# Attention scores and their row maxima formed head by head in one fused instruction, with masked exponentials left unnormalised and small normalisation steps on GpSimd

### Which function is being tuned?

```python
# block 0: 12 heads of 32, weighted mask; adj holds 0 or a weight, 128 x 128 per graph
scores = einsum('bhqd,bhkd->bhqk', q, k) / sqrt(32) + beta * adj
scores = where(adj > 0, scores, -9e15)
out = softmax(scores) @ v
# block 1, two layers, directed graph convolution
u = u_left * triu(adj) + u_right * tril(adj, -1)    # from h, h @ W_left.T, h @ W_right.T
e = exp(u) * adj
attention = e / (sum(e) + 1e-10)
ctx = attention @ (h @ W_lin.T + b)
h = relu((ctx - mean) / (std(ctx, ddof=1) + 1e-3) * a + b)
# block 2, two layers
a = softmax(h @ h.T / sqrt(384)); delta = a * adj
attn = delta / (sum(delta) + 1e-10)
ctx = (attn * upper) @ hl + diag(attn) * hs + (attn * lower) @ hr
h = relu((ctx - mean) / sqrt(var(ctx) + 1e-12) * g + beta)
# block 3: 12 heads, adj as additive bias
a = softmax(q @ k.T * 384**-0.5 + adj)              # rows whose scores are all 0 give 0
out = (a @ v) @ Wo.T + bo
```

### What does the change do?

The scores are now taken head by head: twelve fused instructions on VectorE each add the edge term to 128 columns of PSUM, scale by a negative factor, write the result and leave its row minimum, which is the negated maximum. The edge terms are brought to the unscaled size of the scores for this (the adjacency by a GpSimd instruction before the last block, beta once at the start). The exponentials read the negated scores with scale -1. A score bank is now released by the fused instruction of its last head. In the graph convolutions the exponentials times adjacency go on without division; the row total enters where the context is normalised: in ScalarE's square (directed layers) and in GpSimd's small instructions. The variance's epsilon and the shift of each layer norm move from VectorE to GpSimd. The marks of the parts that VectorE no longer has are taken out of its list; the others keep their order.

```diff
+UNSCALED = {GAT: WS * WS * HD ** 0.5, GRAPHORMER: WS * WS * D ** 0.5}
...
-        return ["scored"] * HPC + (["sums"] * (C + 2) if layer == GRAPHORMER else [])
+        return ["scored"] * H + (["sums"] * (C + 2) if layer == GRAPHORMER else [])
...
-        return ["scored", "exped"]
+        return ["exped"]
...
-        return ["handed"] * 2 + ["soft"] if directed else ["handed"] * 3 + ["soft", "soft"]
+        return ["soft", "total"] if directed else ["soft", "total", "soft"]
...
-        return name not in ("flip", "send", "send_low", "finish", "aturn") and not (name == "context" and directed)
+        return name not in ("norm", "exp", "flip", "send", "send_low", "finish", "aturn") and not (name == "context" and directed)
...
-    return RELEASE[name], step, j if name == "scores" else 0
+    return RELEASE[name], step, HPC * (C - 1) + j if name == "scores" else 0
...
+                    if layer == DIG_B:
+                        nc.gpsimd.tensor_scalar(A[s][:, 0], A[s][:, 0], UNSCALED[GRAPHORMER], None,
+                                                ALU.mult).then_inc(done[s]["edged"], 1)
...
                 elif name == "stats":
 
-                    wait_for(pool, r, s, "handed", step, 2)
+                    wait_for(pool, r, s, "handed", step, 1)
+                    nc.gpsimd.tensor_scalar(VE[s][:, i:i + 1], MV[s][:, i, 1:2], 1e-5, None,
+                                            ALU.add).then_inc(done[s]["root"], 1)
+                    wait_for(pool, r, s, "root", step, 0)
                     nc.gpsimd.tensor_tensor(RS[s][:, i:i + 1], VE[s][:, i:i + 1], powers[:, 0, 0:1],
                                             ALU.pow).then_inc(done[s]["root"], 1)
+                    wait_for(pool, r, s, "root", step, 1)
+                    nc.gpsimd.tensor_scalar(NM[s][:, i:i + 1], RS[s][:, i:i + 1], MV[s][:, i, 0:1], -1.0, ALU.mult,
+                                            ALU.mult).then_inc(done[s]["shift"], 1)
                 elif name == "scores":
 
                     if i > 0:
                         wait_for(pool, r, s, "sums", ("scores", layer, i - 1), C + 1)
-                    wait_for(pool, r, s, "scored", step, HPC - 1)
                     for c in range(C):
                         some = slice(HPC * c, HPC * (c + 1))
+                        wait_for(pool, r, s, "scored", step, HPC * c + HPC - 1)
                         nc.gpsimd.tensor_tensor(PARTS[s][:, some], T[s][:, i, some, 0:P // 2], T[s][:, i, some, P // 2:P],
                                                 ALU.add).then_inc(done[s]["sums"], 1)
...
+                    if layer in (DIG_A, DIG_B):
+                        wait_for(pool, r, s, "total", ("soft", layer, None))
+                        nc.gpsimd.tensor_scalar(SR[s][:, i:i + 1], SD[s][:, i:i + 1], SD[s][:, i:i + 1], 1e-12, ALU.mult,
+                                                ALU.mult).then_inc(done[s]["root"], 1)
...
-                        nc.gpsimd.tensor_scalar(VE[s][:, i:i + 1], VE[s][:, i:i + 1], 1e-3, None,
-                                                ALU.add).then_inc(done[s]["root"], 1)
+                        nc.gpsimd.tensor_scalar(VE[s][:, i:i + 1], VE[s][:, i:i + 1], 1e-3, SD[s][:, i:i + 1], ALU.add,
+                                                ALU.mult).then_inc(done[s]["root"], 1)
...
                     else:
-                        nc.gpsimd.tensor_scalar(VE[s][:, i:i + 1], SS[s][:, i:i + 1], 1.0 / D, 1e-12, ALU.mult,
+                        wait_for(pool, r, s, "root", step, 0)
+                        nc.gpsimd.tensor_scalar(VE[s][:, i:i + 1], SS[s][:, i:i + 1], 1.0 / D, SR[s][:, i:i + 1], ALU.mult,
                                                 ALU.add).then_inc(done[s]["root"], 1)
-                        wait_for(pool, r, s, "root", step, 0)
+                        wait_for(pool, r, s, "root", step, 1)
                         nc.gpsimd.tensor_tensor(RS[s][:, i:i + 1], VE[s][:, i:i + 1], powers[:, 0, 0:1],
                                                 ALU.pow).then_inc(done[s]["root"], 1)
...
                 elif name == "context":
                     if layer in (DIR_A, DIR_B):
                         wait_filled(act, r, s, step)
-                        src = bank_of(r, s, step)[:, 0:D]
+                        wait_for(act, r, s, "total", ("soft", layer, None))
+                        nc.scalar.activation(SQUARED[s], bank_of(r, s, step)[:, 0:D], ACT.Square, scale=SR[s][:, i:i + 1],
+                                             accum_out=SS[s][:, i:i + 1]).then_inc(done[s]["squares"], 1)
                     else:
                         wait_for(act, r, s, "mixed", step)
-                        src = HN[s][:, i]
-                    nc.scalar.activation(SQUARED[s], src, ACT.Square,
-                                         accum_out=SS[s][:, i:i + 1]).then_inc(done[s]["squares"], 1)
+                        nc.scalar.activation(SQUARED[s], HN[s][:, i], ACT.Square,
+                                             accum_out=SS[s][:, i:i + 1]).then_inc(done[s]["squares"], 1)
                 elif name == "norm":
 
-                    wait_for(act, r, s, "shift", step)
+                    wait_for(act, r, s, "shift", ("stats", layer, i))
...
-                    wait_for(act, r, s, "scored", step)
+                    wait_for(act, r, s, "scored", ("scores", layer, g), HPC * c + HPC - 1)
                     if layer == GRAPHORMER:
                         wait_for(act, r, s, "sums", ("scores", layer, g), c)
                     for h in range(HPC * c, HPC * (c + 1)):
                         last = nc.scalar.activation(T[s][:, g, h], T[s][:, g, h], ACT.Exp, bias=MX[s][:, g, h:h + 1],
-                                                    accum_out=SM[s][:, g, h:h + 1])
+                                                    scale=-1.0, accum_out=SM[s][:, g, h:h + 1])
...
-                    hand_over(nc.vector.tensor_scalar(B0[s], a, 0.0, MASKED, ALU.is_le, ALU.mult), r, s, step, 0)
+                    hand_over(nc.vector.tensor_scalar(B0[s], a, 0.0, MASKED * UNSCALED[GAT], ALU.is_le, ALU.mult), r, s, step, 0)
...
                     hand_over(nc.vector.bn_stats(ST[s][:, i], X[s][:, i]), r, s, step, 0)
-                    hand_over(nc.vector.bn_aggr(MV[s][:, i], ST[s][:, i]), r, s, step, 1)
-                    nc.vector.tensor_scalar(VE[s][:, i:i + 1], MV[s][:, i, 1:2], 1e-5, None,
-                                            ALU.add).then_inc(done[s]["handed"], 1)
-                elif name == "norm":
-
-                    wait_for(v, r, s, "root", ("stats", layer, i))
-                    nc.vector.tensor_scalar(NM[s][:, i:i + 1], RS[s][:, i:i + 1], MV[s][:, i, 0:1], -1.0, ALU.mult,
-                                            ALU.mult).then_inc(done[s]["shift"], 1)
+                    nc.vector.bn_aggr(MV[s][:, i], ST[s][:, i]).then_inc(done[s]["handed"], 1)
...
                 elif name == "scores":
 
                     edge = B0[s] if layer == GAT else A[s]
-                    scale = (1.0 / HD ** 0.5 if layer == GAT else 1.0 / D ** 0.5) / (WS * WS)
-                    heads = T[s][:, i].rearrange("p (c h) k -> p c h k", h=HPC)
-                    for h in range(HPC):
-                        wait_filled(v, r, s, step, h)
-                        nc.vector.scalar_tensor_tensor(
-                            out=heads[:, :, h, :], in0=bank_of(r, s, step, h)[:, 0:D].rearrange("p (c k) -> p c k", c=C),
-                            scalar=scale, in1=edge[:, i, :].unsqueeze(1).broadcast_to((P, C, P)), op0=ALU.mult,
-                            op1=ALU.add).then_inc(done[s]["scored"], 1)
-                elif name == "exp":
-
-                    g, c = i
-                    some = slice(HPC * c, HPC * (c + 1))
-                    wait_for(v, r, s, "scored", ("scores", layer, g), HPC - 1)
-                    nc.vector.tensor_reduce(MX[s][:, g, some], T[s][:, g, some], AX_X, ALU.max,
-                                            negate=True).then_inc(done[s]["scored"], 1)
+                    if layer == GRAPHORMER:
+                        wait_for(v, r, s, "edged", ("aturn", DIG_B, None))
+                    for n in range(H):
+                        c, h = n // HPC, n % HPC
+                        if c == 0:
+                            wait_filled(v, r, s, step, h)
+                        nc.vector.tensor_tensor_reduce(
+                            T[s][:, i, n], bank_of(r, s, step, h)[:, c * P:(c + 1) * P], edge[:, i], scale=-1.0 / UNSCALED[layer],
+                            scalar=3.0e38, op0=ALU.add, op1=ALU.min,
+                            accum_out=MX[s][:, i, n:n + 1]).then_inc(done[s]["scored"], 1)
...
-                    hand_over(nc.vector.tensor_tensor(AM[s][:, i], AM[s][:, i], MX[s][:, i], ALU.min), r, s, step, 1)
+                    hand_over(nc.vector.scalar_tensor_tensor(out=AM[s][:, i], in0=AM[s][:, i], scalar=-1.0, in1=MX[s][:, i],
```

(48 more changed lines are left out.)

### Where does the old version spend its time?

The page is one execution under the profiler, slowest core; times in us unless marked ns, Lnnn a source line. Parts: engine busy times, 40 slices in busy tenths (PEclk is TensorE's granted clock), DMA queues, the critical chain, the costliest instruction groups (busy, mean ns, idle before and its releaser), DMA issues. The chain is left out here.

```text
span 2827.8 us, 85379 instructions
## 1 busy us (share of the span) xinstructions
PE 2684.8 (95%) x32384; PEld 2018.8 (71%) x32384; DVE 2458.8 (87%) x6758; ACT 1940.5 (69%) x6754; POOL 1410.7 (50%) x2331
## 2 busy tenths in 40 slices
PE   5789999999999999999999999999999999999996
PEld 4567777777777777777777777777777777777764
DVE  7878888889888888889889889888899889888885
ACT  7557676676677776676676776776776676766653
POOL 1745554554544554554554544554555544544553
PEclk9999999999999999999999999999999999999998
DMA  7322332233232332332233332333233233332320
GB/s 204 103 50 54 58 66 56 57 65 60 52 65 55 58 65 56 56 66 58 55 65 61 55 61 60 59 60 58 57 63 65 49 62 62 57 58 54 56 40 23
DMA packets 546322, 175.69 MB, mean 62 GB/s; under 512 B 513664, under 2 KB 545664, under 8 KB 545664
## 3 DMA queue, kind: packets, MB, share of 16 engines
q1 hardware_dynamic: 536704, 157.64, 30.2%
q10 hardware_dynamic: 9216, 12.59, 1.3%
HBM read 31.72 MB, written 12.58 MB: 16 GB/s over the span
## 5 line engine op out<-in xcount | busy, mean ns | idle before, releaser
L991 PE MATMUL bank<-w_hi,ht 128*128 128x384 f16 x3840 | 1041.9, 327 | 0.3 <-DVE t L920 0.3
L991 PE MATMUL bank<-ht,w_hi 128*128 128x128 f16 x9216 | 823.7, 220 | 41.7 <-DMA ht<-qk 34.0
L991 PEld LDWEIGHTS bank<-ht,w_hi 128*128 128x128 f16 x9216 | 722.7, 98 | 117.0 <-issue 66.9
L991 PE MATMUL bank<-ht,w_lo 128*128 128x128 f16 x4608 | 800.1, 220 | 0.0
L991 PE MATMUL bank<-w_lo,ht 128*128 128x384 f16 x1920 | 627.5, 327 | 0.0
L729 ACT ACTIVATE t<-t,few 128x128 f32<-128x128 f32 x1536 | 595.9, 398 | 7.7 <-POOL qk L602 1.9
L991 PEld LDWEIGHTS bank<-w_hi,ht 128*128 128x128 f16 x3840 | 379.4, 99 | 229.8 <-issue 3.5
L991 PEld LDWEIGHTS bank<-ht,w_lo 128*128 128x128 f16 x4608 | 453.7, 98 | 0.0
L588 POOL TENSOR_TENSOR h<-h,row 128x384 f32<-128x384 f32 x256 | 258.2, 1009 | 173.7 <-DVE h L970 173.6
L593 POOL TENSOR_TENSOR few<-few,powers 128x1 f32<-128x1 f32 x256 | 141.5, 553 | 380.8 <-DVE few L828 380.5
L720 ACT ACTIVATE qk<-bank 128x256 f16<-128x256 f32 x576 | 210.1, 377 | 167.5 <-PE bank L991 167.4
(11 more groups left out here) (123 smaller groups left out, 5398.8 us busy)
## 6 DMA issues: line engine op xcount, KB each, us to landing
x<-in_x_dram SPq DMA_DIRECT2D x64, 192.0 KB, 2.3
out_dram<-h ACTq DMA_DIRECT2D x64, 192.0 KB, 1.9
ht<-qk SPq DMA_TRANSPOSE x384, 2.8
w_hi<-in_weights_dram SPq DMA_DIRECT2D x9, 576.0 KB, 5.0
w_lo<-in_weights_dram SPq DMA_DIRECT2D x8, 576.0 KB, 5.3
adj<-in_adj_dram SPq DMA_DIRECT2D x64, 64.0 KB, 2.2
row<-in_rows_dram SPq DMA_DIRECT2D x1, 1920.0 KB, 9.7
row<-in_rows_dram SPq DMA_DIRECT2D x1, 1536.0 KB, 10.9
```

Of the source, the lines that this page charges most:

```text
L991: m = nc.tensor.matmul(out, a, b, start=(first and n == 0), stop=(last and n == 3 * len(left) - 1))
```

### What were the times without the change?

| what | value |
|---|---|
| median time of three runs | 2837.81 us |
| span of the profiled execution | 2827.8 us |
| time of the fastest and slowest run | 2836.07, 2843.9 us |
| TensorE (PE) busy | 2684.8 us, 95% |
| TensorE weight loads (PEld) | 2018.8 us, 71% |
| VectorE (DVE) busy | 2458.8 us, 87% |
| ScalarE (ACT) busy | 1940.5 us, 69% |
| GpSimd (POOL) busy | 1410.7 us, 50% |
| reading of the accumulator after a fused multiply and sum on VectorE (line 944) | 20.9 us, 256 times, 81 ns each |
| TensorE's longest summed wait for a DMA (the turned h, line 991) | 41.0 us, 43 times |

### What happened to the run time?

Change in run time: +4.9%.

The changed kernel takes 2975.95 us (median of 4 runs, 2973.18 to 2982.47) against 2837.11 us before (4 runs). The ratio is 1.049, with a 95% interval of 1.0472 to 1.0507: 139 us slower, where 19 us faster was forecast. The profiled execution spans 2980.6 us against 2827.8 us.

A forecast was written before the change was run, and what follows sets the result against it. TensorE was taken to bound the kernel most of the time; 6 us at the start, 4 us at the end and 9 us in the middle sum to 19 us of 2837.8, giving 2819 us, between 2792 and 2842 us.

The forecast's parts named there:

- TensorE bounds the kernel, and only its 143 us of idle time are open: Whole span: TensorE, busy 275.49 of 280 us mid-kernel, sets the time; a lighter VectorE can win only from 143 us idle.
- GpSimd is 51% busy and takes over the small ones: Normalisations: GpSimd, 51% busy in the middle stretch, takes VectorE's small adds and reciprocals; no cost was set for this.
- VectorE loses about 180 us of occupation: VectorE, whole span: without the normalising multiply (75.9 us), shift (53.0 us) and small instructions, about 180 us less, 6%.
- Twelve fused instructions take 3.6 us against 3.74 us: no gain, no loss: Score part on VectorE: twelve fused instructions at 0.3 us each replace four wide adds (1.88 us) and three maxima (1.86 us).
- The masked exponentials without the division shorten the chain: Graph convolutions: a 0.30 us multiply leaves each of four layers, part of an estimated 6 us shorter chain per graph.
- Some 6 us at the start and 4 us at the end come back: Pipeline filling and draining: the shorter chain per graph counts nearly in full, 6 us at the start, 4 us at the end.
- The way to a longer time that was named: Score banks held 2.7 us: TensorE waiting 0.3 us at 128 score parts adds 38 us, ending at 2857 us; slower 0.14.

### Why was the prediction wrong?

**The main cause.** The change moved two small steps of each layer norm (the epsilon of the variance and the shift, one number per row each) to GpSimd, where they stand with the power in one step of 1.33 us instead of 0.55 us. GpSimd is only 57% busy, but it works through a fixed order in which these steps stand directly ahead of bias additions and normalisation steps of other graphs, and TensorE and VectorE wait for those. The period of a graph became that of a loop through all engines, 44.80 us, instead of the 42.39 us that TensorE set. Shown: with the two steps back on VectorE alone the kernel took 2870.6 us, 105 of the 139 us less; moving them alone, on the kernel before, made it 2934.6 us, 3.35% slower. And it is the place in the order that matters, at least for a part: with one bias addition per graph put ahead of such a step, and no work taken away, the kernel took 2948.3 us, 28 us less. For the other places it is read from the trace and not tested: on the chain of waits, followed back from each instruction to what released it last, each of its 87 such steps in 1400 us is followed by the next piece of GpSimd's order, never by the reader of its own result.

**The second cause.** The fused scores cost 55 us on top of the moved steps: with the scores formed as before, the kernel took 2921.3 us. Without the moved steps they cost some 40 us (2870.6 us with them, 2830.9 us without). The likely way is the length of the unbroken block. The twelve fused instructions take 2.54 us in the first attention block, ahead of the low half of a projection that TensorE wants, where the four adds took 1.87 us and the maxima stood elsewhere. I estimate from this 0.67 us for each of 64 graphs, 43 us. TensorE's wait for that low half fell from 43.9 to 14.1 us with the scores as before. In the last attention block the adds and maxima stood nearly together, 4.2 us, and there the fused form is shorter. Undoing this also takes away GpSimd's 0.87 us per graph for the adjacency and the late release of the banks. Neither shows up on the chain of waits, but no run took either away alone.

**Point by point.**

- "TensorE bounds the kernel, and only its 143 us of idle time are open." That was right as a ceiling for a gain. It was read as if it said how safe the other side was. TensorE's 4.5 us of idle time in a middle stretch of 280 us say nothing of how much slower another engine's step may get before a loop through it takes over. With 64 graphs, 2.4 us more per graph are 154 us, and the reserve ahead of that was never worked out.
- "GpSimd is 51% busy and takes over the small ones." This is the step that failed. Their price was set at zero, even a gain for the saved hops between engines, because GpSimd was half idle. The page of before already showed that 380.5 us of its idle time was spent waiting in its order for the statistics, and its timeline showed work of other graphs directly behind that wait. The step grew by 0.78 us, and nearly three of the four per graph lay on the loop. Put at nothing, the two moved instructions cost 98 us by themselves.
- "VectorE loses about 180 us of occupation." Right in direction, undersized: it was 270 us of busy time, above all because the score part got lighter too (with the scores formed as before VectorE was busy 2333.5 us, 145 us more). It brought nothing, since VectorE then waited at the fixed places of its order: for ScalarE ahead of the projections' low halves 177.0 us where it had been 91.4 us, for GpSimd's bias ahead of the residual 65.4 us where it had been 3.3 us.
- "Twelve fused instructions take 3.6 us against 3.74 us: no gain, no loss." The duration was too high: they start 0.21 us apart, accumulator reads included, 2.5 us in all. The conclusion failed all the same, since the fused scores made the kernel slower although they are less work. The comparison was of sums, and the likely price is the length of the piece that stands in front of other work, 2.54 us against 1.87 us in the first attention block.
- "The masked exponentials without the division shorten the chain." Right, and small: this part alone took 2830.9 us against 2836.6 us, 0.24% less, and with the division put back into the whole change it took 8.7 us more.
- "Some 6 us at the start and 4 us at the end come back." They did not. The parts ahead of the start of the eleventh graph and behind that of the fifty-sixth lost 22 us each. In the first 280 us TensorE's idle time rose from 61.6 to 68.8 us, at a mean granted clock of 0.92 where it had been 0.95.
- The way to a longer time that was named, TensorE waiting for score banks that are held longer, did not happen, but for one wait of 0.9 us in the whole trace.

The two moved instructions took 255 and 273 ns on GpSimd, and on VectorE before 154 and 207 ns, so that VectorE was 1.7 and 1.3 times as fast. The Trainium skill, in "GPSIMD Engine Reference", section "4.1 Engine selection", recommends VectorE for elementwise work, with GpSimd about twice as slow where there are two inputs and roughly at line rate where there is one. The epsilon has one tensor input, and the shift one with a factor per row beside it; for both the trace shows GpSimd slower, by less than two times.

### What carries over to other kernels?

Where every engine walks a fixed order, the idle share of an engine is no measure of what it can take over. Look at what stands directly behind the place where the new work goes, and at how long that has been ready: each 0.1 us there can be paid once per tile. When work is taken from one engine and given to another, the order has to be made anew, since an order that fitted the old durations can turn into a loop of waits with the new ones, as it did here. Small dependent instructions on an engine that others wait for can be dearer than their busy time suggests, and a longer unbroken block can delay what stands behind it even if the total work shrinks.

### What did the hardware show that was not expected?

Two engines slowed each other where nothing in the program ties them. The instruction that forms the scaled reciprocals on VectorE (128x384 out, two small inputs from SBUF) took 560 ns before and 1002 ns after, though it was not changed. In the kernel after it runs from 1523.41 us while GpSimd's bias addition still runs until 1524.05 us:

```profile
L886 DVE SCALAR_TENSOR_TENSOR h<-few 128x384 f32<-128x384 f32 x64 | 64.1, 1002 | 2.2
```

```profile
1523.06 0.99 POOL L577 TENSOR_TENSOR v<-v,row 128x384 f32<-128x384 f32 x1
```

```profile
1523.41 1.06 DVE L886 SCALAR_TENSOR_TENSOR h<-few 128x384 f32<-128x384 f32 x1
```

It ends 0.42 us after GpSimd's, so it looks as if it was held until about then. 57 of the 64 began under such a bias addition, and no other one took over 0.7 us. With the layer norm's steps back on VectorE, where the two no longer meet, it took 558 ns:

```profile
L940 DVE SCALAR_TENSOR_TENSOR h<-few 128x384 f32<-128x384 f32 x64 | 35.7, 558 | 2.2
```

The other way round, GpSimd's first small instruction of the directed layers' normalisation took a mean of 415 ns after, against 274 ns before. The 55 long ones of the 128, near 0.6 us, all ran beside a VectorE instruction with two SBUF inputs (h<-t,qk of line 820). The Trainium skill, in "SBUF — State Buffer", section "SBUF: two separate sides", says that VectorE and GpSimd share a pair of ports as an exclusive lock, which a VectorE instruction with two SBUF inputs takes against a GpSimd one that reads SBUF. The instructions here agree with that. Since the steady part repeats itself, such a meeting happens for nearly every graph or for nearly none. The meeting of VectorE's reciprocals with the bias is not the cause of the loss: they took 560 ns with the layer norm's steps moved alone, which still cost 98 us, and 558 ns with the bias put ahead, where 111 us of loss remained. What GpSimd's slowed instructions cost, which lie on the loop, was not isolated.
